# A decoder layer with routed experts: the opening's calls in another sequence, and bias products regrouped

### What is the reference?

```python
x = x + attn(layernorm(x), W_q, W_k, W_v, W_out)          # 16 heads of 8, softmax over 256 keys
x = x + xattn(layernorm(x), ctx, mask, Wq, bq, ..., bo)   # 16 heads of 64, softmax over 64 keys
h = layernorm(x)
logits = h @ w_router.T                                   # 8 experts, the top 2 with softmax weights
for e in range(8):
    h1 = gelu(h @ w1[e].T + b1[e])                        # 128 -> 512
    mixed += combine[:, e] * (h1 @ w2[e].T + b2[e])       # 512 -> 128
x = x + mixed
```

### Which lines change?

On all five engines the calls of the iterations from -5 to -1 are written out one by one in another sequence, and the loop begins at 0. Up to there the same calls are made. On TensorE `vectors` and `rows` come first, then `fold(0)`, the transposition of the first sequence and the other folds between query and key products; key and value units stand between the score calls. SyncE's loads have another order, and VectorE's constants are made in several portions. Some calls get waits of their own for buffers that they share. In `cross_scores` the bias rows' products of both halves of 512 columns come ahead of the others. In `down` one bias product of 256 columns replaces two of 128. The diff, cut:

```diff
             ps = for_scores(b, m)
             r_rows = slice(b % 2 * HALF, b % 2 * HALF + NPIECE)
-            for k in range(2):
-                cols = slice(k * 512, (k + 1) * 512)
+            tokens, halves = slice(m * P, (m + 1) * P), (slice(0, 512), slice(512, 1024))
+            for cols in halves:
                 eng.matmul(ps[:, cols], ones_b[r_rows, :], r_t[r_rows, cols], start=True, stop=False)
-                last = three_passes(ps[:, cols], x2t_hi[:, m * P:(m + 1) * P], x2t_lo[:, m * P:(m + 1) * P],
-                                    a_hi[:, cols], a_lo[:, cols], start=False)
+            for cols in halves:
+                eng.matmul(ps[:, cols], x2t_hi[:, tokens], a_hi[:, cols], start=False, stop=False)
+                eng.matmul(ps[:, cols], x2t_hi[:, tokens], a_lo[:, cols], start=False, stop=False)
+            for cols in halves:
+                last = eng.matmul(ps[:, cols], x2t_lo[:, tokens], a_hi[:, cols], start=False, stop=True)
             last.then_inc(sem["xs_ps"], 1)
...
             ps = small.take(pe, "down", t)
+            eng.matmul(ps[:, 0:TN // P * D].rearrange("p (m d) -> p m d", d=D), ones_b[0:NPIECE, :],
+                       b2_of(t).unsqueeze(1).to_broadcast([NPIECE, TN // P, D]), start=True, stop=False)
             for m in range(TN // P):
-                eng.matmul(ps[:, m * D:(m + 1) * D], ones_b[0:NPIECE, :], b2_of(t), start=True, stop=False)
                 for f in range(FB):
                     last = eng.matmul(ps[:, m * D:(m + 1) * D], hidden[t % 2][:, f, m * P:(m + 1) * P],
-                                      w2_of(t)[:, f * D:(f + 1) * D], start=False, stop=(f == FB - 1))
+                                      w2_of(t)[:, f * D:(f + 1) * D], start=False,
+                                      stop=(m == TN // P - 1 and f == FB - 1))
             last.then_inc(sem["down"], 1)
...
-        for j in range(-5, NB + 4):
+        vectors()
+        rows()
+        fold(0)
+        turn_x(0)
+        fold(1)
+        qk(0)
+        fold(2)
+        turn_x(1)
+        values(0)
+        fold(3)
+        key_side(0)
+        qk(1)
+        value_bias()
+        max_scores(0, 0)
+        key_side(1)
+        max_scores(0, 1)
+        max_scores(0, 2)
+        max_scores(0, 3)
+        max_scores(0, 4)
+        value_side(0)
+        turn_x(2)
+        max_scores(0, 5)
+        max_scores(0, 6)
+        value_side(1)
+        max_scores(0, 7)
+        key_side(2)
+        value_side(2)
+        turn_max(0)
+        max_scores(1, 0)
+        value_side(3)
+        key_side(3)
+        max_scores(1, 1)
+        qk(2)
+        max_scores(1, 2)
+        key_scores(0, 0)
+        max_scores(1, 3)
+        key_scores(0, 1)
+        max_scores(1, 4)
+        times_v(0, 0)
+        key_scores(0, 2)
+        times_v(0, 1)
+        key_scores(0, 3)
+        key_scores(0, 4)
+        times_v(0, 2)
+        max_scores(1, 5)
+        values(1)
+        times_v(0, 3)
+        key_scores(0, 5)
+        key_scores(0, 6)
+        times_v(0, 4)
+        max_scores(1, 6)
+        times_v(0, 5)
+        key_scores(0, 7)
+        times_v(0, 6)
+        times_v(0, 7)
+        max_scores(1, 7)
+        key_side(4)
+        turn_o(0)
+        turn_max(1)
+        value_side(4)
+        turn_attn(0)
+        turn_x(3)
+        key_side(5)
+        max_scores(2, 0)
+        project(0)
+        max_scores(2, 1)
+        key_scores(1, 0)
+        value_side(5)
+        key_scores(1, 1)
+        qk(3)
+        max_scores(2, 2)
+        turn_x2(0)
+        times_v(1, 0)
+        key_scores(1, 2)
+        max_scores(2, 3)
+        times_v(1, 1)
+        cross_scores(0, 0)
+        key_scores(1, 3)
+        key_scores(1, 4)
+        cross_scores(0, 1)
+        times_v(1, 2)
+        times_v(1, 3)
+        key_scores(1, 5)
+        key_scores(1, 6)
+        times_v(1, 4)
+        key_scores(1, 7)
+        times_v(1, 5)
+        max_scores(2, 4)
+        for j in range(0, NB + 4):
...
-            if j == -4:
-                fold(0, fxk, fxq)
-                fold(1, fxk, fxq)
...
-            if j == -2:
-                for n in range(4):
-                    key_side(n)
-                    value_side(n)
...
-            if j == -4:
-                vectors()
-                rows()
...
-            if j == -4:
-                fold(2, fxv, fxo)
-                fold(3, fxv, fxo)
-                value_bias()
...
+        apply_a(0)
+        apply_a(1)
+        keep_xt(0)
+        part_qk(0)
+        keep_xt(1)
+        part_qk(1)
+        key_keep(0)
+        apply_a(2)
+        keep_v(0)
+        key_keep(1)
+        keep_xt(2)
+        key_keep(2)
+        keep_max(0)
+        key_keep(3)
+        exp_a(0, 0)
+        exp_a(0, 1)
+        part_qk(2)
+        exp_a(0, 2)
+        exp_a(0, 3)
+        exp_a(0, 4)
+        exp_a(0, 5)
+        exp_a(0, 6)
...
+        ones_and_zeros()
+        ones_in_keys(0)
+        norm_constants()
+        ones_in_values()
+        spread_biases()
+        ones_in_keys(1)
+        split_wqk()
+        norm_a(0)
+        counts()
+        norm_a(1)
+        keep_vectors()
+        keep_rows()
+        split_xt(0)
+        keep_fold(0)
+        rest_qk(0)
+        keep_fold(1)
+        split_ctx()
+        split_xt(1)
+        keep_fold(2)
+        norm_a(2)
+        rest_qk(1)
+        keep_fold(3)
+        norm_a(3)
+        keep_value_bias()
+        max_keep(0, 0)
+        max_keep(0, 1)
+        max_keep(0, 2)
+        max_keep(0, 3)
+        max_keep(0, 4)
+        value_keep(0)
+        max_keep(0, 5)
+        max_keep(0, 6)
+        value_keep(1)
+        max_keep(0, 7)
+        split_max(0)
+        value_keep(2)
+        split_xt(2)
+        max_keep(1, 0)
...
+        load("xb", xb[:, :, :], xbias)
+        load("xk_xq", fxk, xk)
+        load("bo_wr_b2", bo_all[:, :], bo.partition_broadcast(P))
+        load("xk_xq", fxq, xq)
+        load("wqk", wqk_raw[:, :, :], attn_w[:, 0:2, :])
+        load_x(0)
+        load("xv_xo", fxv, xv)
+        load_x(1)
+        load("ctx", ctx[:, :], ctx_t)
+        load("xv_xo", fxo, xo)
+        store_r()
+        load_x(2)
+        load("wv_wo", wv_wo[:, :, :], attn_w[:, 2:4, :])
+        load_x(3)
+        store_parts(0)
+        load_stacks(0)
+        store_parts(1)
+        load_stacks(1)
+        store_keys(0)
+        store_keys(1)
+        store_values(1)
+        store_values(0)
...
-            if j == -4:
-                load("wqk", wqk_raw[:, :, :], attn_w[:, 0:2, :])
-                load("xk_xq", fxk, xk)
-                load("xk_xq", fxq, xq)
-                load("xb", xb[:, :, :], xbias)
-                load("ctx", ctx[:, :], ctx_t)
-                load("xv_xo", fxv, xv)
-                load("xv_xo", fxo, xo)
-                load("wv_wo", wv_wo[:, :, :], attn_w[:, 2:4, :])
-                load("bo_wr_b2", bo_all[:, :], bo.partition_broadcast(P))
-                load("bo_wr_b2", wr[:, :], w_router)
-                load("bo_wr_b2", b2_sb[:, :], b2)
...
```

More of the change, by code:

```diff
@@ L344, in tensor_program, with three_passes @@
         pe = Waits(eng, sem)
-        def three_passes(out, w_hi, w_lo, x_hi, x_lo, start=True):
-            eng.matmul(out, w_hi, x_hi, start=start, stop=False)
+        def three_passes(out, w_hi, w_lo, x_hi, x_lo):
+            eng.matmul(out, w_hi, x_hi, start=True, stop=False)
             eng.matmul(out, w_hi, x_lo, start=False, stop=False)
@@ L362, in warm, with fold @@
                            start=True, stop=True)
-        def fold(k, left, right):
+        def fold(k):
+            left, right = (fxk, fxq) if k < 2 else (fxv, fxo)
             pe.wait_ge("xk_xq" if k < 2 else "xv_xo", 32)
@@ L376, in vectors @@
         def vectors():
+            pe.wait_ge("xk_xq", 32)
             pe.wait_ge("spread", 4)
@@ L391, in rows @@
         def rows():
+            pe.wait_ge("const_v", 6)
+            pe.wait_ge("ctx", 16)
             pe.wait_ge("bqk_sum", 1)
@@ L401, in value_bias @@
         def value_bias():
+            pe.wait_ge("xv_xo", 32)
             pe.wait_ge("bv_cols", 1)
@@ L837, in keep_v @@
                 return
-            ac.wait_ge("const_v", 9)
+            ac.wait_ge("const_v", 8)
             ac.wait_ge("pv", 8 * b)
@@ L860, in exp_a @@
                 return
+            ac.wait_ge("r_parts", 2)
+            ac.wait_ge("wqk_split", 2)
+            ac.wait_ge("turn_vec_ps", 1)
             ac.wait_ge("pv", 8 * b + u + 1 - NPROB)
@@ L868, in keep_o @@
                 return
+            ac.wait_ge("r_parts", 4)
             ac.wait_ge("turn_o", 2 * b)
@@ L889, in keep_p @@
             m, q0 = k // 2, 4 * (k % 2)
+            ac.wait_ge("r_out", 16 * NPIECE)
             ac.wait_ge("xo_ps", b)
@@ L939, in keep_y @@
                           y[t % 2][:, :, :]).then_inc(sem[f"y_out_{t % 2}"], 16)
-        for j in range(-5, NB + 5):
+        apply_a(0)
[20 more added lines that the diff above has]
+        exp_a(0, 6)
+        exp_a(0, 7)
+        apply_a(3)
```

(142 more changed lines are left out.)

### What does the profiler show before the change?

How to read it: one execution, slowest core, us unless ns; L and a number is a source line. 1 busy time by engine, 2 the same in 40 slices (tenths; PEclk the granted TensorE clock), 3 DMA queues, 4 the chain that set the end, 5 groups by cost and what they waited for, 6 DMA issues and landing times.

```text
span 931.9 us, 17532 instructions
## 1 busy us (share of the span) xinstructions
PE 769.1 (83%) x6072; PEld 551.8 (59%) x6072; DVE 565.4 (61%) x1206; ACT 460.2 (49%) x850; POOL 432.6 (46%) x556
## 2 busy tenths in 40 slices
PE   4487889898899899897999898989898886486990
PEld 3453455666556556454576767766657675375880
DVE  7665677887878878878646555665654432432431
ACT  0135455474664564563567676675665252143450
POOL 1101453667556667656353543534346463705215
PEclk9687789999999898897899999999999888689895
DMA  4376465665665533534774646475155355456611
GB/s 139 78 193 157 122 173 155 185 146 149 158 177 162 145 102 91 142 88 120 218 206 137 176 159 159 152 180 188 38 189 172 118 165 162 138 166 202 204 54 57
DMA packets 138422, 137.91 MB, mean 148 GB/s; under 512 B 16542, under 2 KB 113838, under 8 KB 138334
## 3 DMA queue, kind: packets, MB, share of 16 engines
q1 hardware_dynamic: 118958, 121.06, 46.1%
q0 software_dynamic: 4096, 8.40, 2.9%
q10 hardware_dynamic: 15280, 7.34, 2.8%
HBM read 85.92 MB, written 50.44 MB: 146 GB/s over the span
## 4 chain that ended last, share of the span: by engine, by line
PE 63%; DVE 11%; issue 7%; ACT 7%; SPq 4%; DMA 3%; POOL 2%; ACTq 1%; another core or an unknown queue 1%; POOLq 0%; DVEq 0%
PE small L661 11%; PE sums L511 6%; PE small L592 6%; DVE max_a L1158 5%; PE big L498 4%; PE big L347 4%; PE small L578 3%; PE big L348 3%; PE big L349 3%; PE sums L347 2%; PE big L474 2%; PE big L361 2%; PE small L659 2%; ACT probs L863 2%; PE sums L348 1%
## 5 line engine op out<-in xcount | busy, mean ns | idle before, releaser
L1158 DVE TENSOR_REDUCE max_a<-big 128x4 f32<-128x1024 f32 x106 | 125.7, 1218 | 68.6 <-PE big L474 68.6
L863 ACT ACTIVATE probs<-big 128x1024 f32<-128x1024 f32 x114 | 110.6, 1028 | 40.1 <-PE big L498 34.2
L1597 POOL DMA_INDIRECT fold_gh<-y_dram,y_slots x64 | 65.5, 1023 | 109.8 <-DMA y_dram<-key_or_y 51.1
L661 PE MATMUL small<-setup_or_hidden 128*128 128x128 f32 x720 | 109.2, 297 | 0.0
L661 PEld LDWEIGHTS small<-setup_or_hidden 128*128 128x128 f32 x720 | 91.7, 199 | 6.4
L1587 POOL DMA_INDIRECT xs_dram<-xn,slots x64 | 64.8, 1013 | 62.1 <-DVE slots L1319 44.7
L511 PE MATMUL sums<-probs,v_cols 128*32 128x256 f32 x1024 | 84.2, 402 | 9.6 <-ACT probs L863 5.2
L1539 POOL TENSOR_TENSOR a_lo<-buffer,a_hi 128x1024 fp32r<-128x1024 f32 x16 | 37.8, 2364 | 115.8 <-ACT a_hi L814 115.8
L1554 POOL TENSOR_TENSOR buffer<-buffer,max_b 128x1024 f32<-128x1024 f32 x32 | 60.8, 1901 | 50.5 <-DVE max_b L1239 49.9
L1562 POOL TENSOR_TENSOR buffer<-buffer,rec_b 128x1024 f32<-128x1024 f32 x32 | 61.1, 1910 | 7.9 <-DVE rec_b L1255 7.9
L925 ACT ACTIVATE setup_or_hidden<-big,setup_or_hidden 128x256 f32<-128x256 f32 x136 | 53.4, 480 | 20.8 <-PE big L349 19.8
(11 more groups left out here) (293 smaller groups left out, 1928.5 us busy)
## 6 DMA issues: line engine op xcount, KB each, us to landing
fold_gh<-w_dram SPq DMA_DIRECT2D x35, 512.0 KB
setup_or_hidden<-w SPq DMA_DIRECT2D x45, 258.0 KB
buffer<-a_all SPq DMA_DIRECT2D x16, 512.0 KB
buffer<-u_all SPq DMA_DIRECT2D x16, 512.0 KB
u_all<-buffer SPq DMA_DIRECT2D x30, 256.0 KB, 3.2
y_dram<-key_or_y ACTq DMA_DIRECT2D x53, 128.0 KB
parts_dram<-parts SPq DMA_DIRECT2D x32, 192.0 KB, 2.4
q_stack<-parts_dram SPq DMA_DIRECT2D x32, 192.0 KB, 4.2
```

What stands on the lines that cost most here:

```text
L661: last = eng.matmul(ps[:, m * D:(m + 1) * D], hidden[t % 2][:, f, m * P:(m + 1) * P], w2_of(t)[:, f * D:(f + 1) * D], start=False, stop=(f ...
L863: eng.activation(probs[u % NPROB][:, :, :].rearrange("p h s -> p (h s)"), big.at("key", b, u)[:, :], ACT.Exp, scale=SCALE_A).then_inc(sem[ ...
L1158: eng.tensor_reduce(max_a[:, m, h0:h0 + 4].rearrange("p (a half) -> p half a", half=2), big.at("max", b, u)[:, :].rearrange("p (half a t) ...
L1597: eng.indirect_dma_start(yb[b % 2][:, at, :], None, y_dram[GROUP_OF[b]], bass.IndirectOffsetOnAxis(ap=y_slots[:, b, at:at + 1], axis=0), b ...
```

### How long did it take before?

| | |
|---|---|
| median of 3 runs | 935.25 us (933.05 to 936.42) |
| the profiled execution: own time, span | 933.62 us, 931.9 us |
| TensorE: products, weight loads | 769.1 us (83%), 551.8 us (59%) |
| VectorE, ScalarE, GpSimd | 565.4 us (61%), 460.2 us (49%), 432.6 us (46%) |
| TensorE's products in 0 to 25, 25 to 50, 50 to 75, 75 to 100, 100 to 125 us | 11.63, 12.82, 16.45, 22.86, 21.75 us |
| clock granted to TensorE there (share of full speed) | 0.93, 0.64, 0.84, 0.84, 0.66 |
| TensorE's products in 200 to 800 us | 534.25 us |

### What happened to the run time?

The edit saved 4.8% of the run time.

| | before | after |
|---|---|---|
| median of 10 runs each | 933.21 us | 887.53 us |
| ratio, 95% interval | | 0.9517 (0.9471 to 0.9564) |
| span of the profiled execution | 931.9 us | 883.3 us |
| TensorE's products | 769.1 us | 735.3 us |
| the loop's first call on TensorE | 122.75 us | 98.68 us |

The kernel became 45.7 us faster. First the head of the page of the changed kernel: the span, and the busy time of TensorE and its neighbours.

A forecast was written before the change was run, and what follows sets the result against it. The prediction took TensorE, 83% busy, to bound the kernel over the whole span, though not in the opening. It summed 935.25 - 12.5 (opening) - 5 (products) = 918 us, range 905 to 930.

The forecast's parts named there:

- both terms of the sum: Whole kernel: 12.5 us saved in the opening and 5 us by the regrouped products, taken from 935.25 us.
- two waits of TensorE: Opening: waits of 8.14 us for the stacks and 5.90 us for the rows of maxima get filled with other calls.
- the opening's gain: Opening: the loop's first call starts near 110 us instead of 122.75 us, 12.5 us saved.
- the 12 to 15 forecast: Opening: batch 0's first key scores, at 74.88 us before, come some 12 to 15 us earlier.
- The step that failed: Opening, behind the first key scores: the calls are the same work, so the loop's first call comes 12.5 us earlier.
- four key and four value units: Opening: standing between batch 0's last maximum scores and the transposition of its maxima, they put 14.4 us between the two.
- 0.08 us on each tile: Tiles: 53 of 106 bias products fall away, the one left is twice as wide; 4 us in all.
- 0.12 us on each cross score call: Cross scores: one switch from bias row to cross product falls away in each of 32 calls, 3.8 us.
- two thirds: Loop: perhaps this share of the products' 8 us reaches the end, since TensorE still waits between some tiles.
- The way to end slower: Opening: bias loads first and x late start batch 0's chain 10 us later; 940 us with VectorE stalls; slower: chance 0.09.

### Why the time fell by more than forecast

The changed kernel took 887.5 us against 933.2 us; 918 us had been forecast, with a range from 905 to 930. The direction held, and both things that were said to save time do save it, but both terms of the sum were too small: the opening's was half of what was measured, that of the products a quarter. The main cause is the opening's new sequence, which alone saved 25.4 us; the regrouped products alone saved 20.1 us.

**The opening: the mechanism held, the term was half the size.** The forecast took two waits of TensorE, 8.14 us for the first stacks and 5.90 us for the rows of maxima, said that other calls would fill them, and put the opening's gain at 12.5 us. The new sequence with the old products, timed alone, took 0.9726 (0.9678 to 0.9775) of the time before, 25.4 us less, and this is the largest part of the result. The first key scores did come 13.4 us earlier, within the 12 to 15 forecast.

**The step that failed was to take that shift as the opening's whole gain**, with the sentence that the calls behind the first key scores are the same work. The stretch from the first key scores to the loop's first call became shorter too, from 47.9 to 37.2 us, though no wait fell away in it: TensorE was idle there for 5.4 us before and 5.7 us after. Its busy time fell from 42.5 to 31.5 us. Of these 11 us, about 1.5 are the query and key products of one batch and two score calls, which now stand ahead of the first key scores, and 0.6 are the regrouped cross scores of one batch. The rest goes with the clock. Before, from 73 to 83 us, in and behind the 5.90 us wait, and again from 104 to 121 us, the granted clock was at the half level of 1.2 GHz, 0.74 on the mean of that stretch; after, it was at the full 2.4 GHz, 1.00. The forecast took durations from rows at either level and left the level out. Over the whole opening TensorE made the same 580 products; it was idle for 39.5 us before and 24.0 us after, and busy for 83.3 us before and 74.6 us after. So of the 24.1 us by which the loop's first call came earlier, 15.5 us are waits, all of them ahead of the first key scores, and 8.6 us are busy time, mostly the clock.

With the clock raised alone, by unused products in four waits of the old sequence, the granted clock was 0.91 up to the first key scores and 0.96 from there to the loop's first call, which came 5.7 us earlier; the time was 0.9958 (0.9917 to 1.0000) of before, 4 us less. Over whole executions on one chip, those with the unused products were granted a mean clock of 0.913 to 0.929, those with the new sequence alone 0.917 to 0.929, and those of the kernel before 0.898 to 0.909. At about the same clock the one saved 4 us and the other 25.4. So the clock is a part, some 4 to 6 us by this comparison, and not the main one; what it gives within the new sequence was not tried apart. The Trainium skill, in TensorE: Matmul & The Clock Gate, section "What's actually happening", says that the throttled state is the default and that activity releases it; the trace agrees, since filled waits raised the granted clock in these two stretches from 0.80 and 0.74 to 0.91 and 0.96.

**No single move explains the sequence.** The forecast named the four key and four value units that stood between batch 0's maximum scores and the transposition. Moved behind it in one piece, they gave 0.9957 (0.9915 to 0.9998) of the time: the transposition came 9.3 us earlier, the first key scores only 1.2 us, because the block is 13.9 us long and the wait 5.90 us. With the unused products as well it was 0.9952. The new sequence places the units one by one: one in the wait for the stacks, two key and three value units between the first maximum scores and the transposition, where TensorE otherwise waits for VectorE's reductions of 1.2 us each, and two behind it. That this spreading brings most of the gain is argued from the timelines, not shown; which of the other moves on five engines brings how much was not tried apart.

**The products: the direction held, the term was a quarter of the size.** The forecast put 0.08 us on each tile and 0.12 us on each cross score call, 8 us, of which 5 were to reach the end. Both regroupings alone, in the old sequence, took 0.9783 (0.9714 to 0.9852) of the time, 20.1 us less; the tile's bias alone 0.9887 (0.9839 to 0.9935). In the traces a tile's product is 0.30 us shorter (2.40 to 2.10 us) and a cross score call 0.29 us (2.33 to 2.04 us). The forecast took a bias product's own length, corrected for width and overlap, and forgot the changes around it. Start to start, the step from the last f32 product to the tile's second bias is 0.21 us, from the bias to the next f32 product 0.155 us and from that to the one behind it 0.21 us, where two f32 products in a row are 0.11 us apart. A second bias in the middle of the tile therefore costs about 0.10 + 0.155 + 0.10 = 0.35 us, of which the wider first one takes back 0.05. In the cross scores the forecast had counted only one of three such steps.

**How much reaches the end was wrong in both directions.** The forecast let two thirds through everywhere. In the iterations without tiles no gain shows: the lead, the time by which the changed kernel makes the same call earlier, was 26.2 us at batch 3 and 26.2 us at batch 9. In those with five tiles nearly all of it came through: 5 x 0.30 + 2 x 0.29 = 2.1 us an iteration were to be had, and the iterations there became 1.9 us shorter (50.3 to 48.4 us from batch 12 to 13 by the traces).

**The sum from the traces.** The lead is 24.1 us at the loop's first call, 26.2 us at batch 9, 32.7 us at batch 11, 40.3 us at batch 15 and 48.6 us at the end. The 15.9 us from batch 11 on, where the tiles' second products are, stand against 53 x 0.30 + 12 x 0.29 = 19.4 us of shorter products. The 6.5 us between batches 9 and 11, ahead of the first of these, belong to neither term. Of them 3.8 us came between batches 9 and 10, where the granted clock was 0.86 before and 0.95 after, and no run traced them to a call: with the tile's bias alone regrouped, which changes nothing up to there, 4.7 us came between batches 9 and 11. The end of a trace scatters as well. With the new sequence alone the lead was 19.1 us at the loop's first call, 17.1 us at batch 15 and 26.2 us at the end, behind unchanged products. So the two timed parts, 0.9726 for the sequence and 0.9783 for the products, whose product is 0.9515 against the measured 0.9517, tell the split better than one trace.

**The way to end slower did not occur.** It held that the bias vectors and rows at the front of TensorE's program and the late load of x would set batch 0 back by 10 us. The first transposition of x came at 18.68 us instead of 22.97, since TensorE began at 8.44 us instead of 9.66, waited 0.51 us instead of 2.21 for the bias vectors' rows, and had one fold call ahead of it instead of two.

### What carries over to other kernels?

Where an engine waits in an opening, count all its idle time up to the first steady call and the clock of its busy time, not only the longest waits: here the forecast counted two waits, 14 us, and the loop's first call came 24 us earlier. A block of work longer than the wait that it is moved into only shifts the chain, as 13.9 us of units in a wait of 5.90 us did. The new sequence splits the block into calls and spreads them over several waits; that the split is what helps was not tried apart. A narrow product of another kind between wide ones is priced by start-to-start times around it, not by its own length.

### What did the runs show of the hardware?

A bias product of 3 rows in bf16 between f32 products of 128 rows cost 0.35 us, though its own record is 0.22 us and 128 columns of it pass in about 0.05 us (the 256-column one is 0.054 us longer). The step into it and the step between the two f32 products behind it are each 0.10 us longer than the 0.11 us between other f32 products, and the step out of it, 0.155 us, comes on top. The same shows in the cross scores: 0.33 us into the bias row, 0.32 out of it and 0.33 to the next, against 0.23 us between their other products of 512 columns, and also 0.23 us from one bias row straight to the next. Whether the type or the number of rows makes the step was not separated. The Trainium skill, in TensorEngine Tiling (Array Packing), section "Key Properties", says that a change of the tiling mode drains TensorE; the longer steps fit that, but no run here shows that 3 rows count as another mode.

Unused products also raised the granted clock: with 150 of them in four waits it was 0.91 and 0.96 instead of 0.80 and 0.74 up to and behind the first key scores, and the loop's first call came 5.7 us earlier. In three of the four waits they ran right up to the call that was waited for, and whether they held it up was not separated.
